# An AdaLN block with a selective scan and routed experts on one Trainium2 core: the carried scan states are copied by ScalarE instead of GpSimd

## The chip, the core and the metric

The kernel runs on one core of a Trainium2 chip. The core has a matrix engine (TensorE, PE in the rows), VectorE (DVE), ScalarE (ACT), GpSimd (POOL) and a queue that issues transfers (SyncE, SP). Each engine works through its own instructions in order; semaphores order the engines among each other. The metric is the device time of one execution in microseconds, as the median of several runs.

## The reference, cut to what matters

The input has 8 batches of 1024 tokens with 256 channels. Each batch goes through a modulated layer norm, a selective scan with 16 states per channel, a second modulated layer norm and a layer of 8 experts of which each token takes 2.

```python
    h = _layernorm(x, axis=-1) * (1 + ca) + sa
    x = x + ga * _L0_attn_ref(h, ...)          # the scan
    h = _layernorm(x, axis=-1) * (1 + cb) + sb
    x = x + gb * _L0_ffn_ref(h, ...)           # routed experts
# inside the scan
        x_dbl = jnp.einsum('bld,ed->ble', u, W_x)
        dt = jax.nn.softplus(jnp.einsum('blr,dr->bld', dt_raw, W_dt) + b_dt)
        A_bar = jnp.exp(dt[..., None] * A)
        dB_u = (dt * u)[..., None] * B_sel[:, :, None, :]
        _, h = jax.lax.associative_scan(_combine, (A_bar, dB_u), axis=1)
        y = jnp.einsum('bldn,bln->bld', h, C_sel)
```

The scan runs along the tokens: h[t] = A_bar[t] * h[t-1] + dB_u[t], for each channel and state. y sums the 16 states of a channel, weighted by C.

## The kernel before

A batch is cut into two halves of 512 tokens (c = 0 and 1). The 256 channels times 16 states of a half are 32 units; the 128 partitions of a unit hold 32 channels times 4 states, and its free axis holds the 512 tokens. So a batch has 64 units, u = 0 to 31 in its first half and 32 to 63 in its second, 512 units in all. Eight units in a row are a group: they share four of the states, and the groups of a batch are numbered 0 to 7. A unit passes through these steps:

- ScalarE makes the decay A_bar with an exponential (`decay`, L724, into one of six buffers `av`; it waits until the scan five units back has freed one).
- VectorE multiplies (`times_b`, L976, into PSUM) and scans (`scan`, L989, into one of 16 places of `h`). A scan in a second half starts from the last state of the same unit of the first half, which stands in `kept`. A scan waits until the sums of the group two back are done, since they free its place in `h`.
- GpSimd multiplies four units at once by C (`times_c`, L1104). In a first half it copies, just before, the last column of these four units into `kept` (L1102), since the product overwrites `h` in place.
- TensorE sums the states of a group (`sums`, L569) once both products of the group are done, into the two PSUM banks of y, which `seed_y` on ScalarE (L807) has filled with the D term.

Around this run the stages of other batches, on the same engines. The next batch's input is normalized by ScalarE (`xh` with w = 0, L866 on XN), transposed by TensorE (L602), read with scale and shift into `hT` by ScalarE (L740), and multiplied by W_x (L611); ScalarE then writes S (L752) and VectorE subtracts on it (L997). The batch before is in its second half: its scan result is read out (L816, `zs`), transposed and added to x, normalized again (L866 on XM), transposed and read into `h2T` (L740), and goes through the logits (TensorE L632, ScalarE L784, TensorE L637, VectorE from L1027), the gates, the experts' inputs (GpSimd L1138) and the expert matmuls (TensorE L676), whose results ScalarE reads as z (L839).

The order of the instructions on each engine is fixed when the program is built. `schedule()` puts every step at a number on a common time line, taken from the table `AT` (an entry that ends in s is the step between neighbours of one kind), sorts them, and each engine walks the sorted list and takes the steps that are its own. An engine that waits for a semaphore therefore holds up everything behind it in its list.

Of the kernel before, what the change touches and what calls it, by code (L numbers as in the profile page):

```python
# [6 lines left out]
ACT = mybir.ActivationFunctionType  # L7
# [11 lines left out]
HS, AS, XG, GL = 8, 6, 2, 2  # L19
# [3 lines left out]

AT = dict(exp=-0.93, mul=0.17, scan=0.35, ch=7.15, Bs=-2.04, y=7.82, stat0=-4.25, stat0s=0.64, rstd0=9.17,
          rsb0=0.36, xh0=13.42, xh0s=0.46, xT0=16.22, xT0h=1.57, xTs=3.3, rxT0=-0.03, wx=3.67, rwx=-0.24, S=-0.5,
          ldx=32.62, gam=43.66, dl0=21.77, dl1=32.96, dls=1.81, rdl=1.02, sp=1.37, dt=8.06, C=24.84, CS=3.7, rC=0.8,
          ddt=35.06, ddts=1.06, ddu=37.17, ddus=1.11, zs=4.19, ldx2=28.06, z=5.05, zX=-0.07, stat1=5.94, stat1s=0.11,
          rstd1=7.25, rsb1=0.65, xh1=9.87, xh1s=0.01, xh1g=3.26, xT1=10.52, xT1h=0.49, xT1s=2.82, rxT1=0.69, lg=14.05,  # L30
          rlg=1.0, lT=0.19, soft=0.37, softe=0.74, top=0.37, gT=1.19, rgT=0.76, gw=8.58, gr=27.83, xg=22.97, xgs=1.77,
          gl=-0.1, f=-3.07, fE=1.57, o=0.87, oX=1.02, out=10.31, md1=-4.98, gates=-3.01, ga=3.62, stat1A=6.6,
          stat1B=6.2, stat1sA=23.15, stat1sB=20.47, rstd1A=7.54, rstd1B=9.74, rsb1A=6.32, rsb1B=3.61, xh1A=13.39,
          xh1B=11.17, xh1sA=1.39, xh1sB=0.49, xh1gA=-7.2, xh1gB=20.35, xT1A=18.55, xT1B=13.48, xT1hA=0.31, xT1hB=0.37,
          xT1sA=39.7, xT1sB=-9.41, rxT1A=-0.39, rxT1B=-0.26, lgA=20.46, lgB=16.34, rlgA=2.04, rlgB=9.4, lTA=3.5,
          lTB=3.6, softA=2.5, softB=0.18, softeA=0.02, softeB=17.34, topA=3.5, topB=2.38, gTA=4.16, gTB=5.26,
          rgTA=2.45, rgTB=15.46, gwA=19.08, gwB=17.37, grA=48.41, grB=41.86, xgA=37.75, xgB=32.54, xgsA=1.16,
          xgsB=1.48, glA=-5.04, glB=-2.58, fA=-2.78, fB=-4.52, fEA=27.48, fEB=26.66, oA=5.19, oB=11.83, oXA=13.27,
          oXB=20.34, outA=19.42, outB=17.26, stat1P=5.08, stat1sP=0.25, rstd1P=6.9, rsb1P=2.55, xh1P=9.63, xh1sP=0.17,
          xh1gP=1.35, xT1P=9.96, xT1hP=0.17, xT1sP=3.42, rxT1P=1.48, lgP=14.25, rlgP=1.03, lTP=0.16, softP=0.61,  # L40
          softeP=0.62, topP=0.7, gTP=0.69, rgTP=1.88, gwP=9.87, grP=27.0, xgP=22.83, xgsP=1.78, glP=-2.97, fP=-2.19,
          fEP=0.88, oP=2.25, oXP=3.68, outP=25.65, rstd0H=-8.44, xh0H=1.09, xh0sH=0.87, xT0H=2.93, xT0hH=0.69,
          xTsH=18.34, rxT0H=-1.29, wxH=8.77, rwxH=-5.53, SH=4.08, dlsH=4.01, rdlH=-1.92, dtH=9.96, CH=30.92, CSH=0.62,
          rCH=-1.55, dl0H=15.33, ldxH=18.25, dduH=7.54, ddusH=1.02, stat0F=8.2, stat0sF=0.16, rstd0F=12.56,
          rsb0F=0.57, xh0F=14.3, xh0sF=0.39, rS=21.76, rSH=-7.38, seed=7.3, x=18.44, mean=15.87, prime=-10.79,
          early=3.6, earlyP=3.27, earlyA=37.77, earlyB=-34.85, halfH=10.01, bn0H=-3.41, rsb0H=6.24, sel=-32.03,
          mdr=-30.77, BsH=-9.2, we=-3.86, openY=0.88, openX=-1.52)
# [55 lines left out]
def beside(b, t, put):  # L106

    put(t + AT["ldx2"], "ldx2", b)
    u0 = UB * b
    for r in range(UB):  # L110
        put(t + r / 2 + AT["exp"], "exp", u0 + r)
        put(t + r // 2 + AT["mul"] + 0.05 * (r % 2), "mul", u0 + r)
        put(t + r // 2 + AT["scan"] + 0.05 * (r % 2), "scan", u0 + r)
        if r % 4 == 3 or alone(u0 + r):
            put(t + r / 2 + AT["ch"], "ch", u0 + r)
    for i in range(2 * NQ):
        put(0.05 * i + AT["BsH"] if b == 0 and i < 2 else t + 4 * i + AT["Bs"], "Bs", 2 * NQ * b + i)
        put(t + 4 * i + AT["y"], "y", 2 * NQ * b + i)
# [145 lines left out]
def adaln_block(nc, x, A_log, WxT, WdtT, b_dt, D_par, Wg, We, be, cT, wmod, out):  # L264
# [3 lines left out]
    with ExitStack() as ctx:  # L268
# [27 lines left out]
        def landed(eng, u, kind):  # L296

            b, c, q, j, hf = unit(u)
            if q == hf == 0:
# [3 lines left out]
                else:  # L303
# [46 lines left out]
        kept = sb("kept", [P, UB // 2])  # L350
# [14 lines left out]
                                                for n in ("s_mean", "s_sq", "s_ln", "s_rd", "s_rs", "s_xh"))  # L365
# [338 lines left out]
        def _(act):  # L704
# [105 lines left out]
            def take_z(b, c):  # L810
# [4 lines left out]
                act.wait_ge(s_dtu, n + 2)  # L815
                act.activation(hT[:, b % 2, :, c * CH:(c + 1) * CH], ps[:, Y:Y + 2], ACT.Copy).then_inc(s_z, 1)  # L816

            last_stat = None
            for s in plan:
                if s[0] == "exp":  # L820
                    decay(s[1])
                elif s[0] == "sp":
                    soft_plus(s[1], s[2])
# [8 lines left out]
                elif s[0] == "fE":  # L832
                    _, b, c = s
                    i = 4 * b + c
# [7 lines left out]
                elif s[0] == "stat":  # L842
                    _, w, b, k = s
# [14 lines left out]
                elif s[0] == "xh":  # L858
                    _, w, b, k = s
# [8 lines left out]
                elif s[0] == "rstd":  # L868
                    w, b = s[1:3]
# [189 lines left out]
        def _(pool):  # L1059
# [113 lines left out]
```

## Time and profile before

| | |
|---|---|
| median of 3 runs | 1139.85 us (1138.73 to 1143.65) |
| the profiled execution | 1137.84 us |
| its span | 1135.8 us |
| VectorE busy | 990.9 us, 87% of the span |
| GpSimd busy | 934.9 us, 82% |
| TensorE busy (matmuls) | 917.4 us, 81% |
| ScalarE busy | 781.4 us, 69% |

The profile is that of a single execution. Its span runs from the first to the last instruction of the program on the core; the execution's own time is 2.0 us more. Busy is the time in which an engine worked on an instruction, as an average over the whole span; waiting is not in it.

### The profile page before, as it was taken

To read this page: it belongs to the slowest core of one execution; us is meant where nothing else is said; L and a number is where in the kernel's file an instruction comes from. 1 tells how busy PE (TensorE), PEld (TensorE's weight loads), DVE (VectorE), ACT (ScalarE), POOL (GpSimd) and SP (SyncE) were. 2 spreads that over 40 slices of the span, in tenths; PEclk is the share of its full clock that TensorE was granted. 3 is DMA by queue.
4 is the path that set the end of the run, shared out by engine and by line. 5 is a ranking of instruction groups with operands and counts; after the bars stand their busy time and mean duration, and the time that the engine had idled before them with its cause. 6 is when DMAs were issued, how large, how long until landed. Compare 5 with 4: busy or idle time off the path is not lost. (4 is left out here: it accounts for less than half of the span.)

```text
span 1135.8 us, 14810 instructions
## 1 busy us (share of the span) xinstructions
PE 917.4 (81%) x4187; PEld 581.1 (51%) x4203; DVE 990.9 (87%) x1294; ACT 781.4 (69%) x1618; POOL 934.9 (82%) x373
## 2 busy tenths in 40 slices
PE   6336544699788988899879988899879988699998
PEld 4002111266555655456545656465536655366886
DVE  2799999999999999999999999999999999994200
ACT  5686789588967898588866897688867595442100
POOL 2376667699989999699988999799979998897553
PEclk9556665599999998899899998999889999899999
DMA  4925241627155534546174635556271716411222
GB/s 124 237 62 140 59 111 38 168 84 194 54 136 159 148 103 102 160 108 171 47 169 125 162 83 130 135 138 151 57 188 48 195 47 150 120 34 62 69 85 71
DMA packets 89793, 131.28 MB, mean 116 GB/s; under 512 B 13280, under 2 KB 73256, under 8 KB 89200
## 3 DMA queue, kind: packets, MB, share of 16 engines
q1 hardware_dynamic: 89712, 130.34, 44.8%
q8 instruction: 33, 0.54, 0.2%
q14 instruction: 48, 0.39, 0.1%
HBM read 54.50 MB, written 8.65 MB: 56 GB/s over the span
## 5 line engine op out<-in xcount | busy, mean ns | idle before, releaser
L1104 POOL TENSOR_TENSOR h<-h,Cr 128x2048 f32<-128x2048 f32 (+1 forms) x131 | 582.0, 4444 | 36.4 <-DVE h L989 13.1
L676 PE MATMUL ps<-xg,we 128*128 128x256 f32 x2048 | 492.5, 397 | 6.4 <-POOL xg L1138 3.6
L676 PEld LDWEIGHTS ps<-xg,we 128*128 128x128 f32 x2048 | 399.8, 199 | 88.6 <-issue 28.4
L724 ACT ACTIVATE av<-dd,An 128x512 f32<-128x512 f32 x512 | 351.0, 714 | 70.6 <-DVE h L989 64.4
L1138 POOL TENSOR_TENSOR xg<-h2T,gbc 128x1024 f32<-128x1024 f32 x128 | 303.3, 2372 | 59.0 <-PE ps L676 42.2
L976 DVE TENSOR_TENSOR ps<-ps,dd 128x512 f32<-128x512 f32 x512 | 326.4, 684 | 3.3 <-DMA dd<-src 2.8
L989 DVE TENSOR_TENSOR_SCAN h<-av,kept,ps 128x512 f32<-128x512 f32 x256 | 313.5, 1264 | 3.1 <-PE ps L569 2.5
L989 DVE TENSOR_TENSOR_SCAN h<-av,ps 128x512 f32<-128x512 f32 x256 | 298.0, 1204 | 11.1 <-PE ps L569 8.3
L569 PE MATMUL ps<-h,gam 128*32 128x512 f32 x1024 | 157.1, 741 | 53.6 <-POOL h L1104 25.2
L569 PEld LDWEIGHTS ps<-h,gam 128*32 128x32 f32 x1024 | 31.1, 124 | 134.4 <-issue 99.9
L1011 DVE TENSOR_TENSOR X<-ps,X 128x512 f32<-128x512 f32 x32 | 21.7, 679 | 64.1 <-PE ps L647 64.1
L1102 POOL COPY kept<-h 128x4 f32<-128x4 f32 x64 | 12.6, 197 | 74.0 <-DVE h L989 74.0
L839 ACT ACTIVATE z<-ps,md 128x256 f32<-128x256 f32 x64 | 26.3, 461 | 60.9 <-PE ps L647 30.8
L616 PE MATMUL ps<-rows,wrow 64*128 64x512 f32 x64 | 41.3, 732 | 20.5 <-ACT src L773 11.2
L647 PE MATMUL ps<-identf,z 128*128 128x128 f32 x128 | 23.5, 313 | 36.2 <-ACT z L839 27.3
L623 PE MATMUL ps<-S,sel 64*128 64x512 f32 x64 | 34.6, 546 | 19.7 <-DVE X L1011 6.7
L1120 POOL TENSOR_TENSOR src<-src,hT 128x1024 f32<-128x1024 f32 (+1 forms) x17 | 37.9, 2235 | 13.9 <-ACT src L760 13.9
L740 ACT ACTIVATE h2T<-ps,md 128x512 f32<-128x512 f32 x32 | 24.7, 773 | 32.5 <-PE ps L602 30.5
L623 PEld LDWEIGHTS ps<-S,sel 64*128 64x128 f32 x64 | 12.9, 204 | 64.1 <-issue 33.2
L866 ACT ACTIVATE XM<-X,rs 128x256 f32<-128x256 f32 x64 | 33.4, 589 | 14.7 <-DVE rs L922 14.7
L748 ACT ACTIVATE rows<-ps 64x512 f32<-64x512 f32 x16 | 9.4, 590 | 49.3 <-PE ps L611 49.3
L780 ACT ACTIVATE Cr<-ps 128x512 f32<-128x512 f32 x64 | 37.1, 583 | 8.8 <-PE ps L623 8.5
(105 smaller groups left out, 812.1 us busy)
## 6 DMA issues: line engine op xcount, KB each, us to landing
dd<-src SPq DMA_DIRECT2D x480, 128.0 KB, 2.4
gbc<-gates SPq DMA_DIRECT2D x128, 256.0 KB, 3.4
X<-in_x SPq DMA_DIRECT2D x8, 1024.0 KB, 6.9
out<-X SPq DMA_DIRECT2D x32, 256.0 KB, 3.5
XN<-in_x SPq DMA_DIRECT2D x7, 1024.0 KB, 7.3
dd<-src SPq DMA_DIRECT2D x16, 256.0 KB, 5.0
we<-in_We SPq DMA_DIRECT2D x2, 1024.0 KB, 10.8
XN<-in_x SPq DMA_DIRECT2D x2, 512.0 KB, 4.5
```

The lines of the kernel that those rows point to most:

```text
L569: e = pe.matmul(ps[32 * j:32 * j + 32, Y + hf], gam[:, b % 2, 2 * j + hf], state(8 * g + 2 * j + hf), start=False, stop=(q == NQ - 1))
L616: e = pe.matmul(bk, wdt[:, hf * P:(hf + 1) * P], dtr[:, c * CH:(c + 1) * CH], start=True, stop=True)
L623: e = pe.matmul(bk, sel[R:P, NQ + q], S[R:P, b % 2, c * CH:(c + 1) * CH], start=True, stop=True)
L676: e = pe.matmul(bk[:, m * 256:(m + 1) * 256], we[:, hf, 2 * ep + e2, m * P:(m + 1) * P], xg[:, i % XG, e2, hf], start=(ep == e2 == m == hf ...
L724: act.activation(av[:, u % AS], step_of(u, 0), ACT.Exp, scale=An[:, 0, i:i + 1]).then_inc(s_a, 1)
L780: release(act.activation(Cr[:, q], mb(s), ACT.Copy), s)
L866: act.activation(xout, xin, ACT.Identity, bias=rs[:, w, 5, k:k + 1], scale=rs[:, w, 4, k:k + 1]).then_inc(s_xh[w], 1)
L976: dve.tensor_tensor(product(u), spread(u // 8), step_of(u, 1), ALU.mult).then_inc(s_bm, 1)
L989: dve.tensor_tensor_scan(state(u), av[:, u % AS], product(u), kept[:, u % 32:u % 32 + 1] if c else 0.0, ALU.mult, ALU.add).then_inc(s_scan, 1)
L1104: pool.tensor_tensor(hu, hu, Cr[:, q:q + 1].to_broadcast([P, n, CH]), ALU.mult).then_inc(s_ch, n)
L1120: pool.tensor_tensor(parts[1], parts[0], hT[:, b % 2, a:z, c * CH:(c + 1) * CH], ALU.mult).then_inc(s_dtu, 1)
L1138: pool.tensor_tensor(xg[:, i % XG], h2T[:, :, 256 * c:256 * c + 256].unsqueeze(1).to_broadcast([P, 2, 2, 256]), gbc[:, i % GL].unsqueeze(2 ...
```

## The change

The copy into `kept` goes from GpSimd to ScalarE. On GpSimd `times_c` loses the copy and waits for ScalarE's before the product. ScalarE gets a new step `kept` for every four units of a first half, an activation with the function Copy, which waits for the scan of the fourth unit. Its place in ScalarE's list comes from a new entry of `AT`. One other entry differs: xh0s, the step between the eight normalizations of a batch's input, is 0.34 instead of 0.46. All other entries are the same.

```diff
-AT = dict(exp=-0.93, mul=0.17, scan=0.35, ch=7.15, Bs=-2.04, y=7.82, stat0=-4.25, stat0s=0.64, rstd0=9.17,
-          rsb0=0.36, xh0=13.42, xh0s=0.46, xT0=16.22, xT0h=1.57, xTs=3.3, rxT0=-0.03, wx=3.67, rwx=-0.24, S=-0.5,
+AT = dict(kept=1.5, exp=-0.93, mul=0.17, scan=0.35, ch=7.15, Bs=-2.04, y=7.82, stat0=-4.25, stat0s=0.64,
+          rstd0=9.17, rsb0=0.36, xh0=13.42, xh0s=0.34, xT0=16.22, xT0h=1.57, xTs=3.3, rxT0=-0.03, wx=3.67, rwx=-0.24,
...
         if r % 4 == 3 or alone(u0 + r):
             put(t + r / 2 + AT["ch"], "ch", u0 + r)
+            if r < UB // 2:
+                put(t + r / 2 + AT["kept"], "kept", u0 + r)
...
+            def keep(u):
+
+                _, c, _, _, _ = unit(u)
+                at = u % (2 * HS) + 1
+                i = u % 32 - 3
+                act.wait_ge(s_scan, u + 1)
+                hu = h[:].rearrange("p s (a l) -> p (s a) l", a=2)[:, at - 4:at]
+                act.activation(kept[:, i:i + 4].unsqueeze(2), hu[:, :, CH - 1:CH], ACT.Copy).then_inc(s_kept, 1)
+
             last_stat = None
             for s in plan:
-                if s[0] == "exp":
+                if s[0] == "kept":
+                    keep(s[1])
+                elif s[0] == "exp":
                     decay(s[1])
...
                 if c == 0:
-                    i = u % 32 - 3
-                    pool.tensor_copy(kept[:, i:i + 4].unsqueeze(2), hu[:, :, CH - 1:CH]).then_inc(s_kept, 1)
-                    pool.wait_ge(s_kept, 8 * b + i // 4 + 1)
+                    pool.wait_ge(s_kept, 8 * b + u % 32 // 4 + 1)
                 pool.tensor_tensor(hu, hu, Cr[:, q:q + 1].to_broadcast([P, n, CH]), ALU.mult).then_inc(s_ch, n)
```

The lists of TensorE, VectorE and SyncE stay as they are, and GpSimd's loses the 64 copies. ScalarE's list changes in three kinds of places that matter below; what stands there repeats in batches 2 to 6. Line numbers of the changed program are 2 higher than before up to L825 and 13 higher behind it (L724 and L726 are the same line, L866 and L879, L740 and L742).

First, ScalarE's list ahead of the seed of y in a first half (L853, L856: statistics of the second norm; L807 and L809: the seed). Before:

```order
L853 ACTIVATE junk,rs<-X 128x256
L856 ACTIVATE junk,rs<-X,rs 128x256
L724 ACTIVATE av<-dd,An 128x512
L878 ACTIVATE rs<-rs,eps 128x8
L880 ACTIVATE rs<-rs 128x8
L807 ACTIVATE ps<-hT,Dga 128x512 x2
```

With the change:

```order
L866 ACTIVATE junk,rs<-X 128x256
L869 ACTIVATE junk,rs<-X,rs 128x256
L827 ACTIVATE kept<-h 128x4
L726 ACTIVATE av<-dd,An 128x512
L891 ACTIVATE rs<-rs,eps 128x8
L893 ACTIVATE rs<-rs 128x8
L809 ACTIVATE ps<-hT,Dga 128x512 x2
```

The copy of unit 11 stands in front of the seed.

Second, ScalarE's list up to the read of the logits (`gam`, L784 and L786; XN is the next batch's input, h2T the input of the logits). Before:

```order
L866 ACTIVATE XN<-XN,rs 128x256
L740 ACTIVATE h2T<-ps,md 128x512
L724 ACTIVATE av<-dd,An 128x512
L866 ACTIVATE XN<-XN,rs 128x256
L740 ACTIVATE h2T<-ps,md 128x512
L724 ACTIVATE av<-dd,An 128x512
L866 ACTIVATE XN<-XN,rs 128x256
L784 ACTIVATE gam<-ps 128x256
```

With the change:

```order
L879 ACTIVATE XN<-XN,rs 128x256
L742 ACTIVATE h2T<-ps,md 128x512
L726 ACTIVATE av<-dd,An 128x512
L879 ACTIVATE XN<-XN,rs 128x256 x2
L742 ACTIVATE h2T<-ps,md 128x512
L726 ACTIVATE av<-dd,An 128x512
L879 ACTIVATE XN<-XN,rs 128x256
L827 ACTIVATE kept<-h 128x4
L786 ACTIVATE gam<-ps 128x256
```

One more normalization stands in front of the second read of h2T, and the copy of unit 27 in front of the read of the logits.

Third, ScalarE's list after the gates (`G`), at the end of the first half (z: an expert result; hT: the next batch's transposed input; Cr: C of the second half). Before:

```order
L791 ACTIVATE G<-ps 64x128
L839 ACTIVATE z<-ps,md 128x256 x2
L724 ACTIVATE av<-dd,An 128x512
L866 ACTIVATE XN<-XN,rs 128x256
L740 ACTIVATE hT<-ps,md 128x512
L724 ACTIVATE av<-dd,An 128x512
L866 ACTIVATE XN<-XN,rs 128x256
L780 ACTIVATE Cr<-ps 128x512
```

With the change:

```order
L793 ACTIVATE G<-ps 64x128
L852 ACTIVATE z<-ps,md 128x256 x2
L726 ACTIVATE av<-dd,An 128x512
L742 ACTIVATE hT<-ps,md 128x512
L726 ACTIVATE av<-dd,An 128x512
L827 ACTIVATE kept<-h 128x4
L782 ACTIVATE Cr<-ps 128x512
```

The two normalizations have moved ahead of this piece, and the copy of unit 31, the last of the half, stands behind the read of hT and an exponential.

## Rows read from the trace of the kernel before

**Rows 1.** Page, engines: busy us, share of the span, instructions

```profile
PE 917.4 (81%) x4187; PEld 581.1 (51%) x4203; DVE 990.9 (87%) x1294; ACT 781.4 (69%) x1618; POOL 934.9 (82%) x373
```

**Rows 2.** Chain that ended last: start us, us, what

```profile
1016.83 2.32 DVE h L989 x2
```

**Rows 3.** List of waits: who waited for whom, us in total, times, longest

```profile
DVE S L997 <- ACT S L752: 12.8, 5, 7.0
...
DVE h L989 <- PE ps L569: 10.8, 9, 2.1
```

**Rows 4.** Timeline of VectorE, batch 3: start us, us, ..., [idle before <-releaser]

```profile
445.41 2.33 DVE L989 TENSOR_TENSOR_SCAN h<-av,ps 128x512 f32<-128x512 f32 x2 [1.52 <-PE ps L569]
...
454.87 0.23 DVE L1027 TENSOR_REDUCE gs<-ps 128x8 f32<-128x64 f32 x1 [0.29 <-PE ps L637]
...
464.86 2.45 DVE L989 TENSOR_TENSOR_SCAN h<-av,kept,ps 128x512 f32<-128x512 f32 x2 [0.29 <-PE ps L569]
...
478.15 0.70 DVE L997 TENSOR_TENSOR S<-ps,S 32x512 fp32r<-32x512 f32 x1 [1.39 <-ACT S L752]
```

**Rows 5.** Timeline of GpSimd, batch 3

```profile
433.99 4.52 POOL L1104 TENSOR_TENSOR h<-h,Cr 128x2048 f32<-128x2048 f32 x1
...
462.85 0.19 POOL L1102 COPY kept<-h 128x4 f32<-128x4 f32 x1 [4.96 <-DVE h L989]
463.18 4.53 POOL L1104 TENSOR_TENSOR h<-h,Cr 128x2048 f32<-128x2048 f32 x1
```

**Rows 6.** Timeline of TensorE, batch 3

```profile
425.72 1.92 PE L569 MATMUL ps<-h,gam 128*32 128x512 f32 x16 [1.00 <-ACT ps L807]
...
432.10 6.48 PE L676 MATMUL ps<-xg,we 128*128 128x256 f32 x16
...
443.42 1.92 PE L569 MATMUL ps<-h,gam 128*32 128x512 f32 x16
...
452.76 1.07 PE L632 MATMUL ps<-h2T,wgp 128*32 128x256 f32 x16 [0.78 <-ACT h2T L740]
...
470.97 3.64 PE L569 MATMUL ps<-h,gam 128*32 128x512 f32 x16
```

**Rows 7.** Timeline of ScalarE, batch 3

```profile
418.20 0.42 ACT L853 ACTIVATE junk<-X 128x256 bf16<-128x256 f32 x1 [0.65 <-DVE X L1006]
...
430.17 0.29 ACT L878 ACTIVATE rs<-rs,eps 128x8 f32<-128x8 f32 x1
...
430.73 1.59 ACT L885 ACTIVATE rs<-rs 128x1 f32<-128x1 f32 x8
...
451.36 0.59 ACT L866 ACTIVATE XN<-XN,rs 128x256 f32<-128x256 f32 x1
451.86 0.76 ACT L740 ACTIVATE h2T<-ps,md 128x512 f32<-128x512 f32 x1
...
465.62 0.78 ACT L740 ACTIVATE hT<-ps,md 128x512 f32<-128x512 f32 x1 [3.85 <-PE ps L602]
...
466.91 0.59 ACT L866 ACTIVATE XN<-XN,rs 128x256 f32<-128x256 f32 x1
```

**Rows 8.** Timelines of ScalarE, TensorE and VectorE, end of batch 2's first half

```profile
341.69 0.59 ACT L866 ACTIVATE XN<-XN,rs 128x256 f32<-128x256 f32 x1
...
345.29 3.42 PE L569 MATMUL ps<-h,gam 128*32 128x512 f32 x16
...
352.17 0.70 DVE L997 TENSOR_TENSOR S<-ps,S 32x512 fp32r<-32x512 f32 x1
```

**Rows 9.** Page, GpSimd's copy (busy, mean ns | idle); line L989, ns min/median/max

```profile
L1102 POOL COPY kept<-h 128x4 f32<-128x4 f32 x64 | 12.6, 197 | 74.0 <-DVE h L989 74.0
...
L989 DVE TENSOR_TENSOR_SCAN h<-av,ps x256: 1187/1204/1222, 34.7 to 963.6; 128x512 f32<-128x512 f32 x128
```

**Rows 10.** TensorE in batch 2; two-microsecond stretch of batch 3 (PEclk: granted clock)

```profile
308.69 5.06 PE L676 MATMUL ps<-xg,we 128*128 128x256 f32 x16
...
434.00:436.00 2.00, 2.00 (x6) 1.64 (x5) 2.00 (x3) 2.00 (x5) 2.00 (x1) 0.50 0.41 122
```

More of the change, by code:

```diff
@@ L21 @@
 BP, BQ, Y, FB, MB = 0, 2, 4, 6, 7
-AT = dict(exp=-0.93, mul=0.17, scan=0.35, ch=7.15, Bs=-2.04, y=7.82, stat0=-4.25, stat0s=0.64, rstd0=9.17,
-          rsb0=0.36, xh0=13.42, xh0s=0.46, xT0=16.22, xT0h=1.57, xTs=3.3, rxT0=-0.03, wx=3.67, rwx=-0.24, S=-0.5,
[L28 to L47, printed above, removed]
@@ new lines @@
+AT = dict(kept=1.5, exp=-0.93, mul=0.17, scan=0.35, ch=7.15, Bs=-2.04, y=7.82, stat0=-4.25, stat0s=0.64,
+          rstd0=9.17, rsb0=0.36, xh0=13.42, xh0s=0.34, xT0=16.22, xT0h=1.57, xTs=3.3, rxT0=-0.03, wx=3.67, rwx=-0.24,
+          S=-0.5, ldx=32.62, gam=43.66, dl0=21.77, dl1=32.96, dls=1.81, rdl=1.02, sp=1.37, dt=8.06, C=24.84, CS=3.7,
+          rC=0.8, ddt=35.06, ddts=1.06, ddu=37.17, ddus=1.11, zs=4.19, ldx2=28.06, z=5.05, zX=-0.07, stat1=5.94,
+          stat1s=0.11, rstd1=7.25, rsb1=0.65, xh1=9.87, xh1s=0.01, xh1g=3.26, xT1=10.52, xT1h=0.49, xT1s=2.82,
+          rxT1=0.69, lg=14.05, rlg=1.0, lT=0.19, soft=0.37, softe=0.74, top=0.37, gT=1.19, rgT=0.76, gw=8.58,
+          gr=27.83, xg=22.97, xgs=1.77, gl=-0.1, f=-3.07, fE=1.57, o=0.87, oX=1.02, out=10.31, md1=-4.98, gates=-3.01,
+          ga=3.62, stat1A=6.6, stat1B=6.2, stat1sA=23.15, stat1sB=20.47, rstd1A=7.54, rstd1B=9.74, rsb1A=6.32,
+          rsb1B=3.61, xh1A=13.39, xh1B=11.17, xh1sA=1.39, xh1sB=0.49, xh1gA=-7.2, xh1gB=20.35, xT1A=18.55, xT1B=13.48,
+          xT1hA=0.31, xT1hB=0.37, xT1sA=39.7, xT1sB=-9.41, rxT1A=-0.39, rxT1B=-0.26, lgA=20.46, lgB=16.34, rlgA=2.04,
+          rlgB=9.4, lTA=3.5, lTB=3.6, softA=2.5, softB=0.18, softeA=0.02, softeB=17.34, topA=3.5, topB=2.38, gTA=4.16,
+          gTB=5.26, rgTA=2.45, rgTB=15.46, gwA=19.08, gwB=17.37, grA=48.41, grB=41.86, xgA=37.75, xgB=32.54,
+          xgsA=1.16, xgsB=1.48, glA=-5.04, glB=-2.58, fA=-2.78, fB=-4.52, fEA=27.48, fEB=26.66, oA=5.19, oB=11.83,
+          oXA=13.27, oXB=20.34, outA=19.42, outB=17.26, stat1P=5.08, stat1sP=0.25, rstd1P=6.9, rsb1P=2.55, xh1P=9.63,
+          xh1sP=0.17, xh1gP=1.35, xT1P=9.96, xT1hP=0.17, xT1sP=3.42, rxT1P=1.48, lgP=14.25, rlgP=1.03, lTP=0.16,
+          softP=0.61, softeP=0.62, topP=0.7, gTP=0.69, rgTP=1.88, gwP=9.87, grP=27.0, xgP=22.83, xgsP=1.78, glP=-2.97,
+          fP=-2.19, fEP=0.88, oP=2.25, oXP=3.68, outP=25.65, rstd0H=-8.44, xh0H=1.09, xh0sH=0.87, xT0H=2.93,
+          xT0hH=0.69, xTsH=18.34, rxT0H=-1.29, wxH=8.77, rwxH=-5.53, SH=4.08, dlsH=4.01, rdlH=-1.92, dtH=9.96,
+          CH=30.92, CSH=0.62, rCH=-1.55, dl0H=15.33, ldxH=18.25, dduH=7.54, ddusH=1.02, stat0F=8.2, stat0sF=0.16,
+          rstd0F=12.56, rsb0F=0.57, xh0F=14.3, xh0sF=0.39, rS=21.76, rSH=-7.38, seed=7.3, x=18.44, mean=15.87,
+          prime=-10.79, early=3.6, earlyP=3.27, earlyA=37.77, earlyB=-34.85, halfH=10.01, bn0H=-3.41, rsb0H=6.24,
+          sel=-32.03, mdr=-30.77, BsH=-9.2, we=-3.86, openY=0.88, openX=-1.52)
```

## The prediction

> **What bounds the kernel now.** I read the table of engine busy times first. VectorE is the fullest, 990.9 us or 87% of the span [rows 1]. The end follows from it: the chain that ended last runs through VectorE's last scans at 1016.8 us, then through GpSimd's and TensorE's work on the last batch [rows 2]. So a microsecond by which the scans come later is a microsecond at the end, and anything else counts only where it makes VectorE wait.
>
> Next I asked which waits VectorE has. In the list of waits its scans stood still for TensorE's sums (L569) nine times, 10.8 us together, and the subtraction on S (L997) for ScalarE's write of S (L752) five times, 12.8 us; the longest of these, 7.0, lies at the start, which leaves four of about 1.45 [rows 3]. VectorE's timeline of batch 3 shows where they fall: 1.52 us at 445.41 (scan of unit 24, which needs the sums of group 1), 0.29 at 454.87 (the routing's maximum, which needs the transposed logits), 0.29 at 464.86 (unit 32, sums of group 2) and 1.39 at 478.15 (S of batch 4) [rows 4]. By the same timeline batches 4 and 6 look like batch 3; batches 2 and 5 have the first and the last of the four just at zero, and about 0.9 at the logits; batch 1 has only the last.
>
> Who is late at these places? For the sums, not GpSimd: its product for group 1 of batch 3 starts at 433.99 and takes 4.52 us, but the sums start at 443.42, 4.9 us after its end [rows 5, 6]. TensorE comes late by its own order: it waits 1.00 us for ScalarE's seed (L807), then for z, and the expert matmuls behind them, begun at 432.10, take 6.48 us [rows 6]. So the path that makes VectorE wait in batches 2 to 6 goes through TensorE and ScalarE, and GpSimd has some 3 us or more to spare on it in a first half.
>
> **The change, part by part.**
>
> *Removed from GpSimd.* 64 copies, 0.33 us each from the copy's start to the product's (462.85 to 463.18) [rows 5], 21 us in all. They are worth nothing to VectorE as long as the sums wait for something else, and they do. Where ScalarE copies in time, products of units 11 to 23 start up to 1 us earlier, where they have that time to spare anyway.
>
> *Added to ScalarE.* 64 activations on 128x4. The trace has none on this tile; nearest are eight on 128x1 that take 1.59 us, 0.20 each [rows 7]. From below that is about the least that any ScalarE activation here takes; from above I take 0.29, the logarithm on 128x8 at 430.17. I take 0.20 (same engine, single small elements, no dependence between neighbours). The Trainium skill, page ScalarE: Activation LUTs, section Rules for kernel authors, budgets about 0.3 us for an ACTIVATE; the rows show 0.20, and by the page's figure the sum below would be about 1.7 us larger.
>
> Laid side by side, the timelines of ScalarE and VectorE show that ScalarE mostly comes to the copy's place after the scan, so it seldom stands still for the new wait; where it does (end of batch 0, and batch 7), it is under 2 us, with exponentials made well ahead. What counts is what stands behind a copy on ScalarE, in four places:
>
> (a) *Seed and z.* The copies of units 3 and 7 stand before the 0.65 us in which ScalarE waits for VectorE at 418.20, and vanish there. The copy of unit 11 stands between the statistics and the seed, for which TensorE already waits [rows 6]. Seed, z, the matmuls behind and the sums of group 1 come 0.20 later, and the wait at unit 24 grows by as much: batches 2 to 7, 6 x 0.20 = 1.2 us.
>
> (b) *Logits.* The copy of unit 23 stands before ScalarE's second pair of h2T reads, and by the smaller step xh0s a normalization of the next batch's rows moves in front of the last h2T read. One such takes 0.50 to the next start (451.36 to 451.86), and ScalarE has no gap there [rows 7]. The last h2T read comes 0.20 + 0.50 = 0.70 later; TensorE already waits 0.78 for it (L632 at 452.76) [rows 6]. The copy of unit 27 and one more normalization stand before the read of the logits, but they fit into the time by which the logits are late. VectorE's wait at the maximum grows from 0.29 to 1.0 and nothing later in the batch gives it back: batches 2 to 6, 5 x 0.70 = 3.5 us. (Batch 1 has no wait there, so nothing; 0.7 at most.)
>
> (c) *Unit 31.* This is the largest. So far GpSimd copies as soon as the scan ends, after 4.96 us idle, at 462.85. In the new order the copy stands behind ScalarE's read of hT and an exponential. ScalarE waits 3.85 us for that hT, until 465.62, and is through with the exponential at 466.91 [rows 7]. So: copy at 466.91, ends 467.11, product starts 0.07 later (the delay from sums to scan in rows 4 and 6), takes 4.53 [rows 5], ends 471.71, sums of group 3 at 471.78 instead of 470.97 [rows 6]. That uses up the 3.3 us that GpSimd had and makes TensorE 0.8 late. Behind these sums in its queue stand the matmuls for the next batch's S, so the wait at 478.15 becomes 2.2. Batches 1, 3, 4 and 6, which all wait there already: 4 x 0.8 = 3.2. In batch 2 the same sum gives 341.69 + 0.20 + 0.07 + 4.53 + 0.07 = 346.56 instead of 345.29, 1.27 late; VectorE took S there without a wait, at 352.17 [rows 8], so a little of it is covered: I take 1.1, and batch 5 is alike: 2.2 us. GpSimd's next product and expert inputs come about 4 us late too; after two of the inputs it waits for TensorE in any case, and is level there.
>
> (d) *Start.* In batch 0 the copy of unit 3 stands behind exponentials that wait for their DMA, several us late, but the first sums wait for gam, which has a DMA of its own to wait for; what is left of the delay by then I put at 0.2 us.
>
> The earlier normalizations help nothing: ScalarE's hT reads wait for TensorE, not for them, and what they free before C (0.3 us) lies in front of the late product.
>
> Sum: 1.2 + 3.5 + 5.4 + 0.2 = 10.3 us. The profiled execution took 1137.84 for a span of 1135.8, and lies 2.0 under the median 1139.85; 1148.1 profiled, **1150** as a median.
>
> **The rivals.**
> 1. *Faster: GpSimd's relief reaches the scans.* If the sums of groups 1 and 2 waited for GpSimd, five copies of 0.33 in each of batches 2 to 7 would come off, 10 us: 1130. For it: in batches 2 to 6 GpSimd works through the first halves almost without a gap. Against it: the 4.9 us between product and sums [rows 5, 6]. It decides only if TensorE's matmuls ahead of those sums end 5 us sooner.
> 2. *Faster: VectorE runs freer.* If VectorE stood still whenever GpSimd copies, the copies' 12.6 us [rows 9] would come back: 1127. Against it: all 256 first-half scans lie within 1187 to 1222 ns, beside a GpSimd that is idle or full [rows 9]. The Trainium skill, page Perfetto Trace Analysis, section Optimizing Scalar/DVE Operations, says that GpSimd and VectorE share an SBUF read port, which would speak for this; the scans' narrow spread does not bear it out.
> 3. *The same: the delays are absorbed.* If the copy at unit 31 came earlier than I reckon, or TensorE made up for it before S, only (a) and part of (b) would be left, 0 to 5 us: 1140 to 1145. For it: ScalarE has idle time in every batch, 3.85 us in one piece at 465.62 alone [rows 7].
> 4. *TensorE's clock.* Behind the seed and z waits TensorE's granted clock is 0.50, its lower level of 1.2 GHz [rows 10]; the same 16 matmuls take 6.48 us in batch 3 [rows 6] and 5.06 in batch 2 [rows 10], where the low stretch is shorter. Longer idle stretches may lengthen this: 1.4 us more in each of batches 2 and 5 and some at the matmuls for S, 3 to 8 us on top: 1153 to 1158. As well it may go the other way in batches 3, 4 and 6, 4 us less.
>
> **How the numbers follow.** The forecast with its clock variants has 0.69, absorption 0.22, the two faster ones 0.06 and 0.03. The likeliest's own range: (c) alone, 5.4, from below: 1145; above, copies of 0.29 (1.5), (b) in batch 1 (0.7) and the clock (about 5): 1157. The 8-in-10 range takes in absorption: 1139 to 1157. One measurement tells about 0.5%, 5.7 us, from no change, so slower means above 1145.6: 0.69; faster 0.09; same 0.22.
>
> **What would show it.** Right: VectorE's waits per batch near 1.0 us at the maximum after the logits and near 2 us before S, the product of unit 31 starting some 4 us after its scan, TensorE's sums of group 3 starting at the end of that product. Wrong: group 3's sums start where they did, or VectorE's waits before S don't grow; then (c) fails, and with it the forecast. ScalarE's copies of 0.3 or more, or clock stretches of another length, would change only sizes.

## The result

The changed kernel takes 1155.16 us (median of 4 runs, 1153.65 to 1162.98), the kernel before 1139.29 us on the same chip (4 runs): a ratio of 1.0145 with a 95% interval of 1.0092 to 1.0197. It is slower by 15.9 us; 1150 was forecast, with a range up to 1157. The profiled executions differ by 15.8 us (1153.65 against 1137.84), their spans by 14.9. Taken as time, the interval of the ratio runs from about 10 to 22 us. In the comparisons of experiments 1 to 8 the kernel before took 1142.5 and 1142.3 us (medians of 17 and 23 runs); against these the loss would be nearer 13 us. Its profile, at 1137.84, is thus of one of its faster executions, and the differences of the profiles of experiments 1 to 4 from it are some 4 to 5 us larger than those of the medians. The ratios are worked out over all runs of a comparison, and can differ by up to 0.2% from the quotient of two medians. Experiments 6 and 11 each had one execution far above their others (1415.03 and 1881.84 us), which is left out here.

Busy times, from the page of the changed kernel:

```profile
PE 934.2 (81%) x4203; PEld 589.7 (51%) x4203; DVE 992.1 (86%) x1294; ACT 787.7 (68%) x1682; POOL 923.8 (80%) x309
```

VectorE's work grew by 1.2 us only [rows 1], so the other 13.7 us of the span are waits. The lists of waits of the changed kernel, first VectorE's, then the one row of GpSimd that is new (us in total, times, longest):

```profile
DVE X L1024 <- PE ps L649: 67.1, 11, 23.7
DVE gs L1040 <- PE ps L639: 24.2, 9, 16.6
DVE S L1010 <- ACT S L754: 19.4, 7, 7.3
DVE X L1019 <- PE ps L658: 9.4, 5, 7.3
DVE h L1002 <- PE ps L571: 9.0, 9, 1.5
...
POOL h L1115 <- ACT kept L827: 108.8, 24, 24.9
```

S took 12.8 us and the scans behind the sums 10.8 [rows 3]; the maximum after the logits (gs, here L1040) and the two additions to X (here L1024 and L1019), most of whose waits lie in the tail behind the last scan, had these rows in the list of the kernel before:

```profile
DVE X L1011 <- PE ps L647: 64.1, 6, 23.7
DVE gs L1027 <- PE ps L637: 20.0, 7, 16.6
...
DVE X L1006 <- PE ps L656: 7.7, 3, 7.4
```

So S grew by 6.6, the logits by 4.2, the additions by 3.0 and 1.7, and the scans' wait for sums fell by 1.8: 13.7.

Batch 4 of the changed kernel, in timelines of ScalarE, GpSimd, TensorE and VectorE (start, us, ..., [idle before <-releaser]), first what surrounds the copy of unit 31, then the logits and the wait at unit 24:

```profile
600.04 0.78 ACT L742 ACTIVATE hT<-ps,md 128x512 f32<-128x512 f32 x1 [2.69 <-PE ps L604]
600.71 0.71 ACT L726 ACTIVATE av<-dd,An 128x512 f32<-128x512 f32 x1
601.33 0.20 ACT L827 ACTIVATE kept<-h 128x4 f32<-128x4 f32 x1
...
601.69 4.53 POOL L1115 TENSOR_TENSOR h<-h,Cr 128x2048 f32<-128x2048 f32 x1 [8.60 <-ACT kept L827]
...
606.28 3.36 PE L571 MATMUL ps<-h,gam 128*32 128x512 f32 x16 [1.16 <-POOL h L1115]
...
612.83 0.70 DVE L1010 TENSOR_TENSOR S<-ps,S 32x512 fp32r<-32x512 f32 x1 [1.51 <-ACT S L754]
...
587.34 1.07 PE L634 MATMUL ps<-h2T,wgp 128*32 128x256 f32 x16 [1.27 <-ACT h2T L742]
...
589.70 0.22 DVE L1040 TENSOR_REDUCE gs<-ps 128x8 f32<-128x64 f32 x1 [1.14 <-PE ps L639]
...
579.39 2.33 DVE L1002 TENSOR_TENSOR_SCAN h<-av,ps 128x512 f32<-128x512 f32 x2 [1.48 <-PE ps L571]
```

GpSimd's product stands idle until the copy, the sums until the product, and VectorE until S behind them. Those are the links of the forecast's chain (c): in batch 3 before, GpSimd copied at once after the scan and TensorE's sums had no wait for it [rows 5, 6]. But VectorE's wait at the end of the chain is not longer in this batch than it was in batch 4 of the kernel before:

```profile
604.36 0.70 DVE L997 TENSOR_TENSOR S<-ps,S 32x512 fp32r<-32x512 f32 x1 [1.61 <-ACT S L752]
```

By the two timelines of VectorE the wait for S grew by 1.52, 1.53 and 2.91 us in batches 2, 3 and 5, by 0.32 and 0.23 in 1 and 6, and fell by 0.10 in 4.

At the logits TensorE waits 1.27 us for h2T instead of 0.78 [rows 6].

The additions to X were not in the forecast, and neither was what TensorE's clock shows. Windows of one batch each (batches 2 to 6, scan start to scan start; then PE busy, granted clock), of the kernel before and of the changed one:

```profile
277.10:400.50 123.40, 108.37 (x518) 0.94 0.50 131
400.50:526.50 126.00, 111.25 (x517) 0.92 0.49 127
...
sum 624.80, PE 550.38; mean PE 110.08
```

```profile
278.40:405.10 126.70, 109.75 (x519) 0.93 0.49 127
405.10:533.30 128.20, 114.67 (x519) 0.88 0.49 126
...
sum 638.70, PE 565.28; mean PE 113.06
```

These five batches hold 13.9 of the 14.9 us. TensorE does the same work in them with 14.9 us more busy time: the same matmuls take longer. Behind the waits for seed and z, the 16 matmuls that took 5.06 us in batch 2 [rows 10] now take as long as they did in batch 3 [rows 6]. TensorE, changed kernel, batch 2:

```profile
307.84 0.63 PE L649 MATMUL ps<-identf,z 128*128 128x128 f32 x4 [2.15 <-ACT z L852]
309.33 0.79 PE L625 MATMUL ps<-S,sel 64*128 64x512 f32 x1 [0.85 <-DVE X L1024]
310.05 6.49 PE L678 MATMUL ps<-xg,we 128*128 128x256 f32 x16
```

So there are two candidates: ScalarE's order, as forecast, and TensorE's clock, which rival 4 had on top of it.

### The profile page after: what moved, and what is told of

It reads as the page before. It is cut to its first block and busy times, and to the rows that moved or that the text cites. A ratio compares the mean times of both kernels' runs of the same rounds, so it can differ in the third digit from the quotient of the medians.

```text
span 1150.7 us, 14826 instructions
## 1 busy us (share of the span) xinstructions
PE 934.2 (81%) x4203; PEld 589.7 (51%) x4203; DVE 992.1 (86%) x1294; ACT 787.7 (68%) x1682; POOL 923.8 (80%) x309
## 5 line engine op out<-in xcount | busy, mean ns | idle before, releaser
L678 PE MATMUL ps<-xg,we 128*128 128x256 f32 x2048 | 502.6, 403 | 5.6 <-ACT z L852 2.8
L678 PEld LDWEIGHTS ps<-xg,we 128*128 128x128 f32 x2048 | 406.9, 203 | 91.8 <-issue 28.6
L726 ACT ACTIVATE av<-dd,An 128x512 f32<-128x512 f32 x512 | 352.4, 713 | 64.3 <-DVE h L1002 57.6
L989 DVE TENSOR_TENSOR ps<-ps,dd 128x512 f32<-128x512 f32 x512 | 326.3, 683 | 4.3 <-DMA dd<-src 3.8
L1024 DVE TENSOR_TENSOR X<-ps,X 128x512 f32<-128x512 f32 x32 | 21.9, 684 | 67.1 <-PE ps L649 67.1
L649 PEld LDWEIGHTS ps<-identf,z 128*128 128x128 f32 x128 | 16.3, 162 | 55.1 <-issue 30.7
L742 ACT ACTIVATE h2T<-ps,md 128x512 f32<-128x512 f32 x32 | 24.7, 772 | 28.9 <-PE ps L604 25.9
L742 ACT ACTIVATE hT<-ps,md 128x512 f32<-128x512 f32 x32 | 24.6, 772 | 28.2 <-PE ps L604 28.0
L879 ACT ACTIVATE XM<-X,rs 128x256 f32<-128x256 f32 x64 | 33.5, 589 | 14.9 <-DVE rs L935 14.9
```

The lines of the kernel that those rows point to most:

```text
L649: e = pe.transpose(bk[:, q * D + m * P:q * D + (m + 1) * P], z2[:, m, q * P:(q + 1) * P], identf[:])
L678: e = pe.matmul(bk[:, m * 256:(m + 1) * 256], we[:, hf, 2 * ep + e2, m * P:(m + 1) * P], xg[:, i % XG, e2, hf], start=(ep == e2 == m == hf ...
L726: act.activation(av[:, u % AS], step_of(u, 0), ACT.Exp, scale=An[:, 0, i:i + 1]).then_inc(s_a, 1)
L742: release(act.activation(dst, mb(s), ACT.Identity, bias=md[:, 6 * w + hf, b:b + 1], scale=md[:, 6 * w + 2 + hf, b:b + 1]), s)
L989: dve.tensor_tensor(product(u), spread(u // 8), step_of(u, 1), ALU.mult).then_inc(s_bm, 1)
```

## The experiments

Each kernel was compared with the kernel before on the same chip; the number of an experiment is that in its name in the expectations (e7 is experiment 7). "Sum of batches 2 to 6" is worked out as in the windows above: 624.8 us before, 638.7 changed.

**1. The change, with unit 31's copy ahead of the read of hT.** Undoes (c) alone.

```diff
-                put(t + r / 2 + AT["kept"], "kept", u0 + r)
+                put(t + r / 2 + AT["kept31" if r == 31 else "kept"], "kept", u0 + r)   # AT: kept31=0.6
```

> The changed kernel (1155.2 us), but the copy of unit 31 stands one step earlier in ScalarE's list: in front of its read of hT, not behind it and an exponential. Theory (c), the late product of unit 31 makes TensorE's sums of group 3 and through them S late: the waits of VectorE before S fall back to what they were before (about 4.3 us over batches 2 to 6, from 10.4), the time to 1149 (1147 to 1151). Rival, ScalarE's load: 64 copies of 0.2 us and the moved normalizations cost the time wherever they stand; then 1153 to 1156.

1152.44 us, ratio 1.0093 (1.0078 to 1.0108). VectorE's list of waits:

```profile
DVE gs L1040 <- PE ps L639: 23.9, 8, 16.6
DVE h L1002 <- PE ps L571: 14.5, 9, 2.1
DVE S L1010 <- ACT S L754: 11.7, 7, 7.1
```

The wait for S is back below that of the kernel before (11.7 against 12.8): the cause of it was the place of this copy. But the scans now wait 14.5 us for sums (9.0 with the change), so at most part of the time comes back: 1147 to 1151 was expected, and the interval overlaps that of the change. Batches 2 to 6 take 631.5 us, 7.2 less than with the change; the last batch and the tail take 3.7 and 3.4 us more (128.7 against 125.0, 111.9 against 108.5).

**2. The same with xh0s = 0.46.** Undoes the moved normalization of (b) too.

```diff
-          rstd0=9.17, rsb0=0.36, xh0=13.42, xh0s=0.34, xT0=16.22, xT0h=1.57, xTs=3.3, rxT0=-0.03, wx=3.67, rwx=-0.24,
+          rstd0=9.17, rsb0=0.36, xh0=13.42, xh0s=0.46, xT0=16.22, xT0h=1.57, xTs=3.3, rxT0=-0.03, wx=3.67, rwx=-0.24,
```

> As the kernel with unit 31's copy early, and in addition the step between the input's normalizations back at 0.46. Theory (b): the normalization in front of the last h2T read costs 0.5 us at the logits in each of batches 2 to 6, so 2.5 us less than that kernel: about 1146 if it runs 1149. Rival, the order of the normalizations is hidden: no difference between the two, under 1 us.

1153.07 us, ratio 1.0099 (1.0083 to 1.0116), no gain, where 2.5 us were expected. The list has gs 19.9, as before the change (20.0), so (b) is where it was said to be; S has 15.4 instead of 11.7. VectorE's waits in a batch sum to 4.4 us as in experiment 1, only at other places.

**3. The kernel before, with unit 31's copy alone on ScalarE, behind the read of hT and an exponential.** (c) without (a) and (b).

```diff
+            if r == 31:
+                put(t + r / 2 + AT["kept31"], "kept", u0 + r)          # AT: kept31=1.1
...
-                if c == 0:
+                if c == 0 and u % 32 == 31:
+                    pool.wait_ge(s_kept31, b + 1)
+                elif c == 0:
```

> The kernel before (1139.3 us); only the copy of unit 31 of each batch goes to ScalarE, to the place behind hT and an exponential and ahead of the normalization that stood there; the other seven copies stay on GpSimd, xh0s is 0.46. Theory (c) alone: 5.4 us by the prediction's sum, so 1144.7 (1143 to 1147), with GpSimd's product of unit 31 waiting some 4 us for ScalarE in batches 1 to 6. Rival, ScalarE's load: eight copies of 0.2 us, 1140 to 1141.

1151.02 us, ratio 1.0083 (1.0067 to 1.0099). One copy in eight on ScalarE gives more than half of the whole loss, 8.5 us by the medians where 5.4 were expected. S waits 16.3 us in all, 3.5 more than before: 1.6 us each in batches 2 and 5, which had no such wait, and within 0.4 us of before in the others. Batches 2 to 6, windows and their sum:

```profile
277.30:403.60 126.30, 112.38 (x519) 0.91 0.49 127
403.60:529.90 126.30, 112.35 (x519) 0.91 0.48 127
...
sum 631.50, PE 561.77; mean PE 112.36
```

6.7 us more than before in these; the rest stands in batch 7 (127.8 against 125.6) and the tail (111.9 against 108.3).

**4. Only the load on ScalarE.** The changed order with 64 copies of the same size into a spare tile, while GpSimd copies itself.

```diff
-                act.activation(kept[:, i:i + 4].unsqueeze(2), hu[:, :, CH - 1:CH], ACT.Copy).then_inc(s_kept, 1)
+                act.activation(spare[:, i:i + 4], mask[:, 0:4], ACT.Copy)
```

> The changed kernel's ScalarE list with all 64 activations at their places, waiting for the same scans and xh0s at 0.34, but they copy four constants into a spare tile, and GpSimd makes the real copies as before and waits for ScalarE nowhere. Theory: only (a) and (b) are left, 1.2 + 3.5 us by the prediction's sum: 1144 (1142 to 1147). Rival, ScalarE's load is the whole cost: 1153 to 1156.

1146.43 us, ratio 1.0037 (1.0015 to 1.0059), as expected for (a) and (b). That leaves about three quarters of the loss to GpSimd's waiting for the copy.

**5 to 7. TensorE's waits filled.** Extra matmuls of zeros onto y (`nil`, L690 in the rows; nothing is added to the result) keep TensorE at work where it would stand still. Experiment 5 is the changed kernel with twelve per batch at the waits for z, 6 the same on the kernel before, 7 the kernel before with them at its other waits too:

```diff
+            def fill(n):
+                for i in range(n):
+                    pe.matmul(ps[:, Y + i % 2], nil[:, 0:P], nil[:], start=False, stop=False)
...
                 if s[0] in SHARED:
+                    if ready and (s[0] == "xT" and s[1] == 0 or s[0] == "o" and not first_o):   # 7 only
+                        fill(4)
                     shared(s)
+                    if s[0] == "o" and first_o:
+                        fill(4)
+                        first_o = False
+                    if s[0] == "gT" and ready:                                                   # 7 only
+                        fill(4)
...
                     sums(s[1])
+                    if s[1] >= 8:                                                                # 7 only
+                        ready = s[1] % 4 != 3 and s[1] < 60
+                    if s[1] >= 8 and s[1] % 8 == 0:
+                        fill(8)
+                        first_o = True
```

> The changed kernel with twelve more matmuls on TensorE per batch, of zeros onto y (128x512 bf16, about 0.2 us each at the granted clock of 1.0): eight behind the sums of a batch's group 0, where TensorE stands still 2.15 us for z, and four behind the transposes of z that follow, where it stands still 0.78 us. They add nothing to the result. Theory (the changed kernel loses time through the low granted clock that follows these waits): the expert matmuls behind them take 3.6 us instead of 6.0 to 6.5, VectorE's waits at the scan of unit 24 (1.25 to 1.5 us in batches 2 to 6) go, and the kernel takes 1145 to 1150 us, ratio to the kernel before 1.003 to 1.010. Rival (the clock is only a companion, the waits come from ScalarE's order): TensorE has 2.4 us more work per batch, the waits stay or grow, 1155 us or more, ratio 1.013 or above.

> The same twelve matmuls per batch in the kernel before, where three batches (3, 4 and 6) wait 1.8 us at the scan of unit 24 and two (2 and 5) don't. Theory of the clock: all of batches 2 to 6 then take about 123.4 us as batches 2 and 5 do, 2.6 us less in each of three and some in batch 7: 1130 to 1135 us, ratio 0.991 to 0.997. Rival: no gain, ratio 1.000 or above.

> The kernel before with these matmuls and with four more ahead of each read-in of the next batch's transposes and each later transpose of z, and behind the transpose of the gates, wherever y is open: TensorE's other waits of 0.4 to 1.5 us in a batch. Theory of the clock: the low stretches near 61, 68 and 102 us of a batch go as well, the sums of group 3 take 1.9 instead of 3.6 us, the wait before S (1.3 to 1.6 us) goes in batches 1, 3, 4 and 6: ratio 0.985 to 0.993. Rival: the added 6 us of work per batch on TensorE make it late, ratio 1.00 to 1.02.

Experiment 5: 1149.06 us, ratio 1.0065 (1.0043 to 1.0086), against 1.0145 (the intervals don't overlap): the waits of the scans at unit 24 are gone in batches 2 to 6, as the theory of the clock had it. Experiment 6: 1144.49 us, ratio 1.0005 (0.9983 to 1.0027), no gain, against that theory's number. Its runs spread from 1136.81 to 1150.53 us, and the profile is that of the slowest: there batches 3 and 6 fall to 123.5 and 123.7 us, but others grow (batch 2 takes 128.8), and low stretches of the clock stand at other places. Experiment 7: 1129.64 us, ratio 0.9898 (0.9876 to 0.9920), by the ratio 11.7 us faster than the kernel before. Its batches 2 to 6, VectorE's waits, and TensorE behind z in batch 4:

```profile
276.40:399.20 122.80, 114.46 (x565) 0.99 0.49 127
399.20:521.50 122.30, 111.61 (x559) 1.00 0.52 133
...
sum 614.90, PE 565.96; mean PE 113.19
```

```profile
DVE gs L1044 <- PE ps L637: 22.4, 7, 16.6
...
DVE S L1014 <- ACT S L769: 7.3, 1, 7.3
```

```profile
548.60 1.90 PE L690 MATMUL ps<-nil 128*128 128x512 bf16 x8
550.82 0.63 PE L647 MATMUL ps<-identf,z 128*128 128x128 f32 x4 [0.32 <-ACT z L856]
551.29 1.03 PE L690 MATMUL ps<-nil 128*128 128x512 bf16 x4
...
552.82 3.72 PE L676 MATMUL ps<-xg,we 128*128 128x256 f32 x16
```

With more matmuls on TensorE the expert matmuls take 3.72 us instead of 6.48 [rows 6], the list has no row of scans that wait for the sums, S has its wait at the start alone, and the granted clock is 0.97 to 1.00 in these five batches. TensorE's low stretches made the waits at unit 24 and at S in the kernel before.

**8. The kernel before with xh0s = 0.34 alone.**

```diff
-          rsb0=0.36, xh0=13.42, xh0s=0.46, xT0=16.22, xT0h=1.57, xTs=3.3, rxT0=-0.03, wx=3.67, rwx=-0.24, S=-0.5,
+          rsb0=0.36, xh0=13.42, xh0s=0.34, xT0=16.22, xT0h=1.57, xTs=3.3, rxT0=-0.03, wx=3.67, rwx=-0.24, S=-0.5,
```

> The kernel before with the smaller step between the normalizations of the next batch (0.34 instead of 0.46) as the only change: GpSimd copies. Forecast's part (b) by itself: the last read of h2T comes 0.50 us later, VectorE's wait at the maximum grows by 0.5 in batches 2 to 6, and with nothing given back the kernel takes 2.5 us more, ratio 1.002. Theory that waits don't add: the wait at the maximum grows but others shrink, and the batches take one of the durations seen so far (123.4 or 126.3 us): with all five at 126.3 the ratio is 1.005, with three as before 1.000.

1144.08 us, ratio 1.0027 (1.0011 to 1.0043). The logits' total is 24.2 us, as in the changed kernel (20.0 before), so the moved normalization makes that wait without any copy. The interval holds the forecast's 1.002 and leaves the second theory's two outcomes, 1.000 and 1.005, just outside.

**9 to 11. The change with these waits filled,** as in 7: the changed kernel (9), experiment 1's (10) and experiment 3's (11).

> The changed kernel with the same extra matmuls of zeros in all of TensorE's waits as in e7_before_fill_all. With the low stretches of the clock gone, what the change costs by ScalarE's order alone is left. In e7 the product of unit 31 ends 3.1 us before the sums of group 3 and VectorE has 0.4 us to spare before S (batch 4); the copy behind the read of hT and an exponential makes the product 4.4 us later, so 1.3 - 0.4 = 0.9 us at S in each of five batches, 4.5 us; the logits up to 0.7 in each, 3.5 us. Theory that the forecast's terms stand and the clock only adds: 4.5 to 8 us above e7, ratio to the kernel before 0.994 to 0.997. Rival, that the whole loss came through the clock: as e7, ratio 0.988 to 0.992.

> The same with unit 31's copy ahead of the read of hT. Theory of the terms: the 4.5 us of unit 31 go, ratio 0.990 to 0.994. Besides, GpSimd's relief may count here: in e7 ScalarE waits 0.95 us for GpSimd's expert input before a read of h2T, on the way to the logits for which VectorE waits 0.7 to 1.25 us in batches 4 to 6; with copies of 0.33 us taken off GpSimd ahead of it these waits shrink, and the ratio could be 0.986 to 0.990.

> The kernel before with the extra matmuls and unit 31's copy alone on ScalarE, behind the read of hT and an exponential. Theory of the terms: 4.5 us above e7, ratio 0.993 to 0.995. Rival (all through the clock): as e7, 0.988 to 0.992.

Experiment 9: 1138.50 us, ratio 0.9986 (0.9964 to 1.0007). That is 8.9 us above experiment 7 by the medians, which come from two chips, and 10 by the ratios, where 4.5 to 8 were expected; the rival's 0.988 to 0.992 lies clear of the interval. Two of its waits, its sum of batches 2 to 6, and unit 31's product and sums in batch 4:

```profile
DVE gs L1057 <- PE ps L639: 22.9, 7, 16.6
DVE S L1027 <- ACT S L771: 12.0, 7, 7.3
```

```profile
sum 624.20, PE 565.99; mean PE 113.20
```

```profile
596.84 4.54 POOL L1132 TENSOR_TENSOR h<-h,Cr 128x2048 f32<-128x2048 f32 x1 [10.65 <-ACT kept L844]
```

```profile
601.44 1.92 PE L571 MATMUL ps<-h,gam 128*32 128x512 f32 x16 [1.63 <-POOL h L1132]
```

With the clock at 0.96 to 0.99 the change still costs 9.3 us in these batches, and S still waits, 0.79 to 0.92 us in batches 1 to 4 and 6, where 0.9 was worked out beforehand. The logits' total is only 0.5 us above experiment 7's (22.9 against 22.4), where up to 3.5 was worked out; instead the first addition to X waits 0.78, 1.23 and 1.44 us in batches 2, 4 and 6, where it had no wait in 7.

Experiment 10: 1132.82 us, ratio 0.9929 (0.9913 to 0.9944), as expected without unit 31's delay. It differs from 9 in the place of this copy alone, on the same chip, and takes 5.7 us less; the two intervals don't overlap. S waits at the start and in no batch from 1 to 7, batches 2 to 6 take 614.2 us (614.9 in 7), and what it loses against 7 stands ahead of batch 2 (2.6 us) and in the tail (3.6). The logits wait in none of batches 2 to 6 (3.2 us in 7), but an addition to X waits 2.0 us instead.

Experiment 11: 1146.62 us, ratio 1.0065 (1.0041 to 1.0090), where 0.993 to 0.995 was expected. The S part came as expected (0.91 us per batch); the logits did not. Its list, and ScalarE ahead of the logits in batch 5:

```profile
DVE gs L1058 <- PE ps L639: 31.0, 8, 16.6
DVE S L1028 <- ACT S L771: 12.5, 7, 7.0
```

```profile
707.22 0.78 ACT L759 ACTIVATE h2T<-ps,md 128x512 f32<-128x512 f32 x1 [2.38 <-POOL xg L1171]
```

The read of h2T waits 2.38 us for GpSimd's expert input, 1.27 in experiment 7. Here GpSimd comes late from unit 31's product and still has its seven other copies in a batch; it doesn't get level before the logits. In experiment 9, where the product is as late and the seven copies are gone, the same read waits 0.37 us; as xh0s differs too, the cause is argued and not isolated.

**12. The copies moved without the three delays.** The filled kernel with xh0s 0.46, copies on ScalarE in batches 1 to 7, unit 31's ahead of the read of hT, and GpSimd's own copies in batch 0.

```diff
-            if r < UB // 2:
+            if b and r < UB // 2:
...
                 if c == 0:
+                    if b == 0:
+                        i = u % 32 - 3
+                        pool.tensor_copy(kept[:, i:i + 4].unsqueeze(2), hu[:, :, CH - 1:CH]).then_inc(s_kept, 1)
                     pool.wait_ge(s_kept, 8 * b + u % 32 // 4 + 1)
```

> The kernel before with the extra matmuls of zeros as in e7_before_fill_all, the step between normalizations left at 0.46, GpSimd's own copies in batch 0, and ScalarE's copies in batches 1 to 7 with unit 31's ahead of the read of hT: the change without its three delays and with TensorE's waits filled. If GpSimd's relief is worth something where it is queued ahead of the logits, the waits for the logits that e7 still has (0.35, 0, 1.25, 0.89, 0.68 in batches 2 to 6, 1.98 in batch 7) shrink: 3 to 5 us below e7, ratio to the kernel before 0.985 to 0.988. If it is worth nothing: as e7, 0.989 to 0.991. Above 0.993 some delay of the copies is left that no step here names.

1132.06 us, ratio 0.9923 (0.9906 to 0.9939). Batches 2 to 6 take 613.9 us, 1.0 less than in experiment 7, so by one profile of each GpSimd's relief is worth about 1 us there at most, not 3 to 5; 2.2 us ahead of batch 2 and 3.3 in the tail take more than that away. The ratio lies between the two outcomes that were worked out (0.989 to 0.991, and above 0.993). The lowest ratio of the study is that of experiment 7, without the change; the intervals of 7, 10 and 12 overlap, so their order is not settled.

## Why the prediction was right, point by point

**Where the time is lost: right.** Busy times of VectorE stay, its waits carry 13.7 of 14.9 us, and GpSimd's relief (busy 934.9 to 923.8) buys nothing. Rival 1 fell: with 64 copies gone the sums still come late.

**(c), the copy of unit 31: right in its links, and the largest; its size by batch was wrong.** Forecast 5.4 us, measured 6.6 at S (0.3 of it at the start). In batches 1 to 6 the product starts 3.3 to 4.3 us after unit 31's scan and the sums at the product's end, as foreseen. The forecast had 0.8 us at S in batches 1, 3, 4 and 6 and 1.1 in 2 and 5, but batches 2, 3 and 5 hold nearly all of it, and low stretches of the clock moved at the same time. That the total came near is partly luck. The link shows by itself where TensorE's waits are filled: S waits 0.91 us in each of batches 1 to 6 in experiment 11, in none in 7, and 9 and 10 differ by 5.7 us. The forecast's sentence that GpSimd is level again after two expert inputs holds in the changed kernel, where 64 copies are gone; experiment 11 shows that it isn't so in general.

**(b), the logits: right in place, and one batch range wrong.** Forecast 3.5 us in batches 2 to 6 and nothing in batches 1 and 7; measured 4.2, of which 2.4 in batches 2 to 6 (waits of 0.88 to 1.14), 0.9 in each of batches 1 and 7. The 0.70 was about met in batches 3, 4 and 6 (0.59, 0.85 and 0.83); batches 2 and 5, which already waited 0.9, hardly changed (0.24 and -0.08). Experiments 2 and 8 tie it to the moved normalization.

**(a), seed and z: the row that went the other way.** Forecast +1.2 at the scans behind sums; their total fell from 10.8 to 9.0. In batches 2 to 6 they grew by 1.7, but not by 0.20 each: batches 2 and 5 went from none to 1.52 and 1.25 with the longer low stretch, batches 3, 4 and 6 fell from between 1.67 and 1.82 to between 1.28 and 1.48, and batch 7 lost its 3.1.

**(d): right. The price of a copy: right for the copy, twice too high for what stands behind it.** Batch 0 takes 0.3 us more (forecast 0.2), and a copy by itself takes the 0.20 us set for it. Changed kernel, lines by cost (busy, mean ns | idle before):

```profile
L827 ACT ACTIVATE kept<-h 128x4 f32<-128x4 f32 x64 | 12.7, 199 | 8.2 <-DVE h L1002 8.2
```

The Trainium skill, page ScalarE: Activation LUTs, section Rules for kernel authors, budgets about 0.3 us for an ACTIVATE; the row shows 0.20, and the measurement decides. But in a full queue what stands behind a copy comes only half of that later: in the timeline of ScalarE the exponential behind unit 23's copy in batch 4 starts 0.09 us after the copy's start,

```profile
579.42 0.19 ACT L827 ACTIVATE kept<-h 128x4 f32<-128x4 f32 x1
579.51 0.71 ACT L726 ACTIVATE av<-dd,An 128x512 f32<-128x512 f32 x1
```

and ScalarE's busy time rose by 6.3 us for 64 copies (781.4 to 787.7), 0.10 each. So (a) should have had 0.6 us and (b) 3.0; in (c) the product waits for the copy's end, and its 0.20 stays.

**The sum: 10.3 us, measured 14.9 in the span and 15.9 by the medians.** The waits that (a), (b) and (c) name grew by 9.0 us together (S 6.6, logits 4.2, scans -1.8). The sum came near this with terms that missed both ways, which is luck; what it lacks is the additions to X (4.7 us) and VectorE's own 1.2. The clock, which the forecast left out of its sum since it could go either way, works on several of these waits. Rival 4's term showed: the matmuls behind z took 1.43 us more in batch 2 (5.06 to 6.49) and 0.96 more in batch 5 (4.99 to 5.95), where it said 1.4, and the measured 1155.16 lies in its 1153 to 1158. How much of the loss is the clock is an estimate only: with TensorE's waits filled the change costs 8.9 us by the medians of experiments 7 and 9 and 10 by the ratios, without 15.9, and the intervals are too wide to settle the difference of 6 to 7 us. Clear of the intervals is experiment 5: filling the waits for z takes the changed kernel from a ratio of 1.0145 to 1.0065. The new waits of the additions to X belong to none of the four terms; they stand behind TensorE's transposes, and as experiment 9 still has 3.4 us of them with the clock at 0.96 and 0.97 in the batches where they stand, their cause stays open.

**What the sum did not see: delays here don't add.** In experiments 1 to 4 a batch takes 126.3 us and VectorE waits 4.4 us in it (with the gaps too short for a row), although the delays put in differ; taking one away (experiment 2 against 1) moved the wait elsewhere. Batches 3, 4 and 6 of the kernel before take nearly as much, 125.9 to 126.2, so in batches 2 to 6 experiment 3 lengthened in the main batches 2 and 5. What holds a batch at that figure stays open: experiment 11 has it too, with the clock at 0.97. The clock is a candidate, and no run tested it: where batches take 126.3 us, its low stretches stand at the same places in one batch after the other (in experiment 3 near 30, 61, 68 and 126 us of each of batches 2 to 6).

## What to carry to other kernels

When a small step goes to another engine, ask first what that engine waits for just ahead of it: here one 0.20 us copy in each batch, behind a read that waits for TensorE, cost some 6 us (experiment 9 against 10), and 21 us taken off GpSimd gave back about 1 at most (12 against 7). Where the engine that feeds the bottleneck runs at two clock levels, time a stall on it by the matmuls behind it as well, and judge a change of order with those stalls filled. Add up delays only as a bound: taking one away may move the wait instead.

## What the runs showed of the hardware

Work that adds nothing made the kernel 1.0% faster. In experiment 7 some 250 more matmuls (64.7 us of TensorE's time in the list of lines) raise the granted clock in batches 2 to 6 from between 0.92 and 0.94 to between 0.97 and 1.00, that is, nearly all the time at the 2.4 GHz level:

```profile
L690 PE MATMUL ps<-nil 128*128 128x512 bf16 x252 | 64.7, 389 | 0.0
```

TensorE's busy time in these batches is 565.3 us in the changed kernel and 566.0 in experiment 7, which does the added matmuls in the same time. Filling some of the waits gave no gain in the kernel before (experiment 6): in its profile low stretches stood behind other waits. And in eight kernels of the study (1, 2, 3, 5, 6, 10, 11 and 12) the tail took 110.8 to 111.9 us instead of 108.3 to 108.5; one or two low stretches of the clock stand in it there that the others don't have.
